# Stencil matmuls in a rounded format on split data, residual by transposes, and a new order of the work

**Profile.** The page is one execution under the profiler, slowest core; times in us unless marked ns, Lnnn a source line. Parts: engine busy times, 40 slices in busy tenths (PEclk is TensorE's granted clock), DMA queues, the critical chain, the costliest instruction groups (busy, mean ns, idle before and its releaser), DMA issues.

```text
span 2155.6 us, 43073 instructions
## 1 busy us (share of the span) xinstructions
PE 2016.0 (94%) x13272; PEld 1639.2 (76%) x13272; DVE 1389.0 (64%) x4453; ACT 1364.2 (63%) x3651; POOL 1418.0 (66%) x1194
## 2 busy tenths in 40 slices
PE   3589999999999999999999999999999999999986
PEld 3367778787788877777877777787877778787765
DVE  2586666776766677676667767667766766776531
ACT  0276666766666676666666666667666666766651
POOL 0266667777666777666677766667776667777653
PEclk9999999999999999999999999999999999999998
DMA  5243332333323233332333333333333332333310
GB/s 178 79 161 113 107 126 96 125 134 130 120 95 128 107 119 135 135 120 94 119 117 119 130 140 113 101 106 130 119 130 131 110 113 99 136 119 130 118 64 10
DMA packets 113031, 251.27 MB, mean 117 GB/s; under 512 B 19427, under 2 KB 83171, under 8 KB 96611
## 3 DMA queue, kind: packets, MB, share of 16 engines
q1 hardware_dynamic: 112994, 250.84, 33.5%
HBM read 242.42 MB, written 8.39 MB: 116 GB/s over the span
## 4 chain that ended last, share of the span: by engine, by line
PE 78%; issue 6%; DVE 6%; DVEq 3%; ACT 2%; POOLq 1%; POOL 0%; ACTq 0%
PE G L393 21%; PE G L387 18%; PE ST L365 10%; PE G L372 5%; PE G L379 5%; PE ST L401 5%; PE G L423 3%; PE C L409 3%; PE G L433 3%; PE G L434 3%; PE G L365 2%; DVE edge L541 1%; DVEq L542 1%; DVE inv_wide L533 1%; PE G L426 1%
## 5 line engine op out<-in xcount | busy, mean ns | idle before, releaser
L553 POOL TENSOR_TENSOR bias<-mask_far,bias 128x512 f32<-128x512 f32 x512 | 689.1, 1365 | 15.3 <-POOLq L341 15.3
L448 ACT ACTIVATE probs<-probs,neg_max 128x256 f32<-128x256 f32 x1024 | 509.0, 499 | 217.3 <-DVE neg_max L511 206.3
L511 DVE CUSTOM_DVE_ANT_0 probs<-ST,bias 128x256 f32<-128x256 f32 x1024 | 382.8, 416 | 230.8 <-PE ST L401 229.4
L365 PE MATMUL ST<-ident,probs 128*128 128x128 f32 x2048 | 275.9, 275 | 3.1 <-ACT probs L448 2.7
L365 PEld LDWEIGHTS ST<-ident,probs 128*128 128x128 f32 x2048 | 236.2, 141 | 50.3 <-issue 25.3
L556 POOL TENSOR_TENSOR prod<-coef,y 128x512 f32<-128x512 f32 x192 | 252.2, 1313 | 32.6 <-issue 23.0
L387 PE MATMUL G<-hT,w_ex 128*128 128x256 f32 x1024 | 237.2, 385 | 18.3 <-ACT hidden L454 17.5
L387 PE MATMUL G<-hT,w_ff 128*128 128x256 f32 x1024 | 236.9, 380 | 1.1 <-ACT hT L441 1.1
L393 PE MATMUL G<-w_ex,hidden 128*128 128x256 f32 x1024 | 235.9, 385 | 0.0
L548 POOL TENSOR_TENSOR rstdB<-varB,consts 128x2 f32<-128x2 f32 x96 | 67.6, 704 | 252.7 <-POOLq L341 252.5
L387 PEld LDWEIGHTS G<-hT,w_ex 128*128 128x128 f32 x1024 | 189.3, 190 | 58.0 <-ACT hidden L454 30.3
(11 more groups left out here) (162 smaller groups left out, 3604.1 us busy)
## 6 DMA issues: line engine op xcount, KB each, us to landing
bias<-in_fside SPq DMA_DIRECT2D x128, 1024.0 KB, 4.8
w_ex<-in_L_cond_Wo SPq DMA_DIRECT2D x32, 1024.0 KB, 5.3
w_ex<-in_L_cond_Wi SPq DMA_DIRECT2D x32, 1024.0 KB, 7.2
ex_rows<-in_ex_rows SPq DMA_DIRECT2D x32, 384.0 KB, 6.5
xT<-in_xT SPq DMA_DIRECT2D x32, 256.0 KB, 2.7
x<-in_x SPq DMA_DIRECT2D x32, 256.0 KB, 2.6
out<-res SPq DMA_DIRECT2D x32, 256.0 KB, 2.2
w_ff<-in_L_cond_W SPq DMA_DIRECT2D x2, 1024.0 KB, 10.0
```

Of the source, the lines that this page charges most:

```text
L365: last = pe.transpose(dst[:, c, r * P:(r + 1) * P], src[:, r, c * P:(c + 1) * P], ident[:, :])
L448: return act.activation(p, p, ACT.Exp, scale=-1.0, bias=neg_max[:, h % 2, r, h:h + 1], accum_out=denom[:, r, column(h):column(h) + 1])
L511: return dve.tensor_tensor_reduce(out=probs[:, h % RING, r, :], in0=ST[h % HEADS_PER_GROUP][:, r, :], in1=bias[:, h // HEADS_PER_GROUP % B ...
L553: return pool.tensor_tensor(out=t, in0=mask_far[:, :, :], in1=t, op=ALU.subtract)
```

**Old kernel.**

| | value |
|---|---|
| time, median of 3 | 2158.8 us |
| the profiled execution's own time | 2157.42 us |
| its span in the trace | 2155.6 us |
| TensorE matmul busy | 2016.0 us, 94% |
| TensorE weight load busy | 1639.2 us, 76% |
| VectorE / ScalarE / GpSimd busy | 64% / 63% / 66% |
| granted TensorE clock, mean | 0.994 |
| share of TensorE in the chain that ended last | 78% |

**Task.**

```python
# layer 2 (attention): x1 = layer_norm(x) * (1 + scale) + shift
x2 = x1 + (ctx @ Wo + bo)                  # ctx: softmax attention, 16 heads
x3 = x2 + gelu2(layer_norm(x2) @ W1 + b1) @ W2 + b2
# layer 3 (one expert of 8 per batch): f = layer_norm(x3 + gelu(x3 @ Wi) @ Wo)
# layer 4: finite differences along both axes
gradv  = grad(A0 * f, 1) + grad(A1 * f, 2)
gradvv = grad2(B0 * f, 1) + grad2(B1 * f, 2) + grad(grad(B2 * f, 2), 1) + grad(grad(B2 * f, 1), 2)
out = maximum(f + (-gradv + gradvv * 0.5) * dt, 0)
```

**Change tried.** The two stencil matrices are kept in f32r, the rounded f32 format. Per batch ScalarE copies each stencil operand into f32r (the high part), VectorE subtracts that from the operand (the rest, in f32r), and TensorE multiplies the matrix with both. The residual is written by transposes, on which the projection accumulates. The orders of all five engines, the use of the banks and the place where the loop body begins are laid out anew; the feed-forward part now ends, and the expert's first part lies, in the body before. The matrices are loaded and rounded in the preparation.

```diff
-        firstT, secondT = sb("firstT", [CH, SEQ]), sb("secondT", [CH, SEQ])
+        firstT, secondT = sb("firstT", [CH, SEQ], f32r), sb("secondT", [CH, SEQ], f32r)
+        first_parts, second_parts = sb("first_parts", [2, CH, DIM], f32r), sb("second_parts", [2, CH, DIM], f32r)
...
+                act.wait_ge(stencil_loaded, 32)
+                act.activation(firstT[:, :, :], s_first, ACT.Copy)
+                act.activation(secondT[:, :, :], s_second, ACT.Copy)
...
+        def residual(pe, dst):
+
+            for r in range(CH):
+                for c in range(CH):
+                    last = pe.matmul(dst[:, r, c * P:(c + 1) * P], x1T_kept_sb[:, c, r * P:(r + 1) * P], ident[:, :], is_transpose=True,
+                                     start=r == 0 and c == 0, stop=False, skip_group_check=True)
+            return last
+
         def projection(pe, dst):
 
             for r in range(CH):
                 for g in range(HALVES):
-                    last = pe.matmul(dst[:, r, :], attnT[:, g, r * P:(r + 1) * P], w_o[:, g, :], start=g == 0, stop=g == HALVES - 1)
-                    if g == 0:
-                        for c in range(CH):
-                            pe.matmul(dst[:, r, c * P:(c + 1) * P], x1T_kept_sb[:, c, r * P:(r + 1) * P], ident[:, :], start=False, stop=False)
+                    last = pe.matmul(dst[:, r, :], attnT[:, g, r * P:(r + 1) * P], w_o[:, g, :], start=False, stop=g == HALVES - 1, skip_group_check=True)
             return last
 
         def stencil(pe, dst):
 
+            terms = [(m, t, k) for k in range(CH) for m, t in ((firstT, first_parts), (secondT, second_parts))]
             for r in range(CH):
-                for k in range(CH):
-                    pe.matmul(dst[:, r, :], firstT[:, k, r * P:(r + 1) * P], diff[:, 0, k, :], start=k == 0, stop=False)
-                    last = pe.matmul(dst[:, r, :], secondT[:, k, r * P:(r + 1) * P], prod[:, 2, k, :], start=False, stop=k == CH - 1)
+                for n, (m, t, k) in enumerate(terms):
+                    for a in range(2):
+                        last = pe.matmul(dst[:, r, :], m[:, k, r * P:(r + 1) * P], t[:, a, k, :], start=n == 0 and a == 0, stop=n == 3 and a == 1)
             return last
...
@@ tensor_body @@
+            if tail is not None:
+                residual(pe, G[0]).then_inc(residual_done, 1)
...
+                pe.wait_ge(attnT_ready, 2)
+                projection(pe, G[0]).then_inc(proj_done, 1)
...
+                pe.wait_ge(act1_ready, 1)
+                feature_major(pe, G[2], w_in, gate).then_inc(mm1_done, 1)
...
+                row_major(pe, G[1], x1T, w_v).then_inc(v_done, 1)
+                pe.wait_ge(exp_done, 1)
+                transposes(pe, ST[0], probs[:, 0, :, :]).then_inc(probsT_done, 1)
+                pe.wait_ge(exp_done, 2)
+                transposes(pe, ST[1], probs[:, 1, :, :]).then_inc(probsT_done, 1)
+            if tail is not None:
+                pe.wait_ge(xn2_ready, 1)
+                transposes(pe, G[0], xn2).then_inc(hT_done, 1)
...
+                output_part(pe, G[2], w_ff2, 1, 1).then_inc(ff2_done, 1)
+            if last is not None:
+                pe.wait_ge(second_parts_ready, 1)
+                stencil(pe, G[0]).then_inc(stencil_done, 1)
...
@@ scalar_body @@
+            if last is not None:
+                act.wait_ge(inner_ready, 1)
+                act.activation(first_parts[:, 0, :, :], diff[:, 0, :, :], ACT.Copy).then_inc(first_high_ready, 1)
+                settle(act, inner_ready, 1)
+                act.wait_ge(prod_second, 1)
+                act.activation(second_parts[:, 0, :, :], prod[:, 2, :, :], ACT.Copy).then_inc(second_high_ready, 1)
...
@@ vector_body @@
+                dve.tensor_tensor(out=first_parts[:, 1, :, :], in0=diff[:, 0, :, :], in1=first_parts[:, 0, :, :], op=ALU.subtract)
...
+                dve.tensor_tensor(out=second_parts[:, 1, :, :], in0=prod[:, 2, :, :], in1=second_parts[:, 0, :, :], op=ALU.subtract).then_inc(second_parts_ready, 1)
```

More of the change, by code:

```diff
@@ L580, in sync_body @@
                 settle(sp, bias_free2, 1)
[L581 to L606, removed]
             if last is not None:
@@ L614, in sync_body @@
                 settle(sp, ex_small_free, 1)
+            if tail is not None:
+                sp.wait_ge(bias_free3, 1)
+            if attention is not None:
+                sp.dma_start(bias[:, 1, :, :, :], side("fside", attention, 1)).then_inc(bias_loaded1, 16)
+            if tail is not None:
+                settle(sp, bias_free3, 1)
+            if attention is not None:
+                sp.wait_ge(x_free, 1)
+            if front is not None:
+                sp.dma_start(x[:, :, :], chunked("x", front)).then_inc(x_loaded, 16)
+            if attention is not None:
+                settle(sp, x_free, 1)
+                sp.wait_ge(mask_free, 1)
+            if front is not None:
+                sp.dma_start(mask_u8[:, :, :], chunked("mask", front)).then_inc(mask_loaded, 16)
+            if attention is not None:
+                settle(sp, mask_free, 1)
+                sp.wait_ge(bias_free0, 1)
+                sp.dma_start(bias[:, 0, :, :, :], side("fside", attention, 2)).then_inc(bias_loaded2, 16)
+                settle(sp, bias_free0, 1)
+            if tail is not None:
+                one = expert_of(sp, tail)
+                sp.dma_start(w_ex2[:, :, :], d["L2_cond_Wo"][one, :, :].rearrange("a (c p) n -> p (a c) n", p=P)).then_inc(ex2_loaded, 16)
+                one = expert_of(sp, tail)
+                sp.dma_start(w_ex1[:, :, :], d["L2_cond_Wi"][one, :, :].rearrange("a (c p) n -> p (a c) n", p=P)).then_inc(ex1_loaded, 16)
             if attention is not None:
@@ L625, in tensor_body @@
         def tensor_body(pe, front, attention, tail, last):
+            if again(last):
+                pe.wait_ge(stencil_read, 1)
             if last is not None:
[L628 to L651, removed]
+                hidden_part(pe, G[0], w_ex1, x3T, 1).then_inc(ex1_done, 1)
@@ L727, in tensor_body @@
             if tail is not None:
+                pe.wait_ge(exp_done, 13)
+                transposes(pe, ST[0], probs[:, 4, :, :]).then_inc(probsT_done, 1)
                 pe.wait_ge(exp_done, 14)
@@ L767, in tensor_body @@
                 pe.wait_ge(attnT_ready, 2)
-                projection(pe, G[2]).then_inc(proj_done, 1)
+                projection(pe, G[0]).then_inc(proj_done, 1)
                 settle(pe, attnT_ready, 2)
             if attention is not None:
+                pe.wait_ge(k_ready, 2)
+            if front is not None:
+                pe.wait_ge(act1_ready, 1)
+                feature_major(pe, G[2], w_in, gate).then_inc(mm1_done, 1)
+                settle(pe, act1_ready, 1)
+            if attention is not None:
+                settle(pe, k_ready, 2)
+                row_major(pe, G[1], x1T, w_v).then_inc(v_done, 1)
                 pe.wait_ge(exp_done, 1)
@@ L778, in tensor_body @@
                 transposes(pe, ST[3], probs[:, 3, :, :]).then_inc(probsT_done, 1)
+            if front is not None:
+                pe.wait_ge(moments2_ready, 1)
+                pe.matmul(G[2][:, 0, 0:2], mean_w[:, :], stat4[:, 2:4], start=True, stop=True).then_inc(stats2_done, 1)
+                settle(pe, moments2_ready, 1)
             if tail is not None:
-                pe.wait_ge(proj_read, 1)
+                pe.wait_ge(hT_ready, 1)
+                hidden_part(pe, G[0], w_ff1, hT, 0).then_inc(ff1_done, 1)
+                settle(pe, hT_ready, 1)
             if attention is not None:
-                row_major(pe, G[2], x1T, w_v).then_inc(v_done, 1)
+                pe.wait_ge(v_ready, 1)
             if tail is not None:
-                settle(pe, proj_read, 1)
+                hidden_part(pe, G[1], w_ff1, hT, 1).then_inc(ff1_done, 1)
+            if attention is not None:
+                settle(pe, v_ready, 1)
+            if front is not None:
+                pe.wait_ge(stats2_read, 1)
+            if tail is not None:
+                hidden_part(pe, G[2], w_ff1, hT, 2).then_inc(ff1_done, 1)
+            if front is not None:
+                settle(pe, stats2_read, 1)
+            if tail is not None:
+                pe.wait_ge(hidden_ready, 1)
+                hidden_part(pe, G[0], w_ff1, hT, 3).then_inc(ff1_done, 1)
             if attention is not None:
@@ L787, in tensor_body @@
                 scores(pe, 1).then_inc(scores_done, 1)
+            if tail is not None:
+                pe.wait_ge(hidden_ready, 2)
+                output_part(pe, G[2], w_ff2, 0, 0)
+                pe.wait_ge(hidden_ready, 3)
+                output_part(pe, G[2], w_ff2, 0, 1)
+                settle(pe, hidden_ready, 3)
+                output_part(pe, G[2], w_ff2, 1, 0)
+            if attention is not None:
+                pe.wait_ge(exp_done, 5)
+                transposes(pe, ST[0], probs[:, 4, :, :]).then_inc(probsT_done, 1)
@@ L797, in tensor_body @@
             if attention is not None:
```

(246 more changed lines are left out.)

486 lines of the change are left out of this document (121 added, 365 removed).

**Effect.** The edit cost 0.73% of the run time.

The changed kernel took 2174.5 us (median of 4 runs, 2172.13 to 2179.92) against 2159.0 us for the kernel before: a ratio of 1.0073 with a 95% interval of 1.0052 to 1.0094. It is slower by about 15.6 us. The profiled execution took 2179.92 us, with a span of 2178.1 us.

What follows compares the result with a forecast made beforehand. The prediction took TensorE to bound the kernel: 2.2 us saved per batch times 32 batches, 71 us, led to 2088 us, and 8 us allowed for new waiting made 2096 us, range 2072 to 2130.

Steps and rivals of the forecast that it cites:

- That TensorE bounds the kernel and less work for it comes off the time nearly whole: Steady stretch: TensorE busy 586.90 of 600 us, only 13.1 us gaps, so removed TensorE work should shorten the time nearly whole.
- That the order of the work can give back little more: Steady stretch: only 13.1 of 600 us on TensorE are gaps, so reordering can give back little more.
- The size of the saving: TensorE, per batch: stencil 3.56 to 1.78 us, residual 0.44 us saved; together 2.2 us times 32 batches, 71 us.
- The guess of the rounded format's price: Stencil matmuls on TensorE: one pass in place of two, half the f32 spacing of 0.22 us, sixteen taking 1.78 us.
- I allow 0.25 us of new waiting per batch.: New waiting in the new order, 0.25 us per batch, 8 us in all, added to the forecast time.
- Engines "with room": Two copies on ScalarE and two subtractions on VectorE added per batch, on engines each near 70% busy, so with room.
- The clock: TensorE in the steady stretch was at the full granted clock; the sum included no term for a lower clock.
- The strongest way to end slower: VectorE's normalisation still needs its 8.39 us; TensorE stands 3.9 us per batch, 125 us, giving 2213 us; slower 0.07.

**Why the prediction was wrong.**

The forecast was 2096 us, faster by 3%; measured were 2174.5 us, slower by 0.7%. The main cause is that in the new order VectorE reads the stencil's result out of its PSUM bank too late, so that TensorE stands 3.3 us in every batch before it can write the second part of the expert's first product into that bank, and behind most of these waits runs at a lower granted clock for some microseconds. With two VectorE copies (the spreading of the inverses, 2.34 us) moved behind that read and nothing else altered, the kernel took 2090.1 us. That this is near the forecast is in part luck, as the sum behind it was wrong: the rounded stencil and the new order gave other shares than it says.

- **That TensorE bounds the kernel and less work for it comes off the time nearly whole.** This step failed. It held for the kernel before, in which TensorE was busy 587 of 600 us. In the changed kernel the work that was saved lies ahead of the wait for the bank and went into it: with the stencil put back to f32 the wait fell from 3.28 to 1.66 us, and the kernel was even faster, 2151.1 us. Without the late read the rounded stencil wins, but by 8 us (2090.1 against 2098.3), because the period stops at about 61 us whichever stencil runs; of 1.4 us less TensorE work per batch 0.2 us came off it. With f32 TensorE is then busy 596 of 600 us; with the rounded stencil it is 584, and what sets the period there stays open.
- **That the order of the work can give back little more.** It gave most of what was gained once the late read was gone. With the f32 stencil, the new order and the spreading moved, the kernel took 2098.3 us against 2160.2 for the kernel before, run beside it, 62 us less; the residual's transposes, at 0.38 us per batch, would be about 12 of these (an estimate). The sum had 57 us for the stencil, 14 for the residual and next to nothing for the order. TensorE stood 0.4 us per batch there in place of 1.4, and was busy 60.7 us in place of 61.8; why the busy time fell by more than the residual's 0.38 us was not tested.
- **The size of the saving.** Nearly right. The stencil was taken to fall from 3.56 to 1.78 us and fell to 2.09; the residual was taken to fall from 0.88 to 0.44 and took 0.50 (1031.61 to 1032.11 us). Together 1.85 us in place of 2.2. The guess of the rounded format's price, half of 0.22 us, was a little low: most of its matmuls start 0.12 us apart, and the first two take 0.42 us together; an f32 matmul takes two instructions at about 0.22. The Trainium skill, "FP8 and Floating Point Precision", section "TensorE Precision Notes", has true f32 as four passes through the array. The trace comes near that if the rounded format takes one: the ratio here, 0.43 to 0.12, is 3.6.
- **"I allow 0.25 us of new waiting per batch."** This is the term that was wrong: it was 3.28 us. The allowance was made for the wait between the projection and the normalised rows, and that place did close up: TensorE waited for those rows 6.5 us in the whole span. The place that the allowance left out is the one where the stencil's bank changes hands. Between the stencil's end and the next use of its bank TensorE has 5.9 us of other work in the new order, where it had 18.6 before, while VectorE has 8.5 us ahead of the read: the modulation (a pair of instructions of the pipeline's front part), the spreading and the sum for the output field, each beside GpSimd. Two of the three durations could have been had from the trace before: the modulation took 2.47 us there and the field sum 1.41. The spreading took 0.36 us at one place and 1.23 at the other there (from 989.84 and 1015.17 us), and 2.34 in its new place.
- **Engines "with room".** VectorE was busy 412 of 600 us before and 450 in the changed kernel, but in the new order it had hardly a moment free between the stencil's end and the read. A share of the period says nothing of the 8.5 us that count.
- **The clock.** The sum had TensorE at the full clock throughout, because the kernel before was there. Behind 15 of 20 waits of 2.9 to 3.5 us the clock was 0.65 to 0.79 in the mean of the next 8 us. The profile's balance per batch (busy share from 400 to 1600 us times the period): before, 61.8 us busy and 1.4 idle; changed, 60.5 busy and 3.4 idle; with the spreading moved, 59.3 busy and 1.6 idle. The 1.2 us of busy time between the last two is put down to the lower clock, for the matmuls are the same. The 8 us behind the 20 waits give about as much, an estimate: 12 at 0.79 and three near 0.66 are 1.4 us per batch short of the full clock.
- **The strongest way to end slower** was named as a wait for the normalised rows, with 2213 us. The kind was right, a wait in the new order that eats the saving; the place was not.

**What to carry to other kernels.**

When TensorE's order is changed, list for every PSUM bank who must read it before it is written again, and add up what stands ahead of that read in the reader's own queue, with durations taken beside the engines that run at the time; the reader's busy share does not tell. Put reads that free a bank ahead of work that nobody waits for: one moved pair of copies was worth 84 us here. And judge a saving on TensorE only after the waits are gone: with the wait in place the shorter stencil made the kernel 23 us slower, without it 8 us faster. A change that brings a cheaper instruction and a new order is worth taking apart: here the order with the residual's transposes was worth 62 us and the cheaper matmuls 8.

**What the runs showed of the hardware.**

- In the changed kernel a matmul of 256 columns in the rounded format came every 0.12 us, where an f32 one took two instructions at 0.22 us, so splitting the data in two and multiplying twice still took 2.09 us in place of 3.56.
- A wait of TensorE cost more than its length. The clock fell behind 15 of 20 waits of 2.9 to 3.5 us in the changed kernel, behind 5 of 21 of 1.3 to 2.3 us with the f32 stencil, behind none of 18 waits of 0.6 to 1.1 us with the spreading moved, but behind all 15 waits of 2.2 us with the new matmuls in the old order. The length of the wait alone does not decide it; what else does was not settled.
- VectorE's modulation, a pair of instructions, took 2.65 us beside GpSimd's maskings and 0.73 us where GpSimd ran one small instruction and then waited.
